# The first three steps of a fused attention and mixture-of-experts layer, reordered, with expert weight halves handled up to two steps later

**Profile.** The page is one execution under the profiler, slowest core; times in us unless marked ns, Lnnn a source line. Parts: engine busy times, 40 slices in busy tenths (PEclk is TensorE's granted clock), DMA queues, the critical chain, the costliest instruction groups (busy, mean ns, idle before and its releaser), DMA issues. The chain is left out here.

```text
span 1799.7 us, 27935 instructions
## 1 busy us (share of the span) xinstructions
PE 1726.4 (96%) x8349; PEld 1383.0 (77%) x8349; DVE 1160.0 (64%) x2282; ACT 752.9 (42%) x1299; POOL 661.6 (37%) x676
## 2 busy tenths in 40 slices
PE   5699999999999998999999999999999999999998
PEld 3477777787777886788888887888888867777776
DVE  6777676777776663455555555555555537878777
ACT  3232232233322222433333334433333358878886
POOL 2554554454544442433333443343343321111110
PEclk9799999999999999999999999999999999999999
DMA  7756777676677747545554546555444429799897
GB/s 252 248 197 215 243 226 219 232 233 197 195 204 220 248 150 221 172 150 177 173 183 169 175 166 210 178 178 181 165 164 170 173 53 192 191 248 218 217 240 191
DMA packets 149933, 352.50 MB, mean 196 GB/s; under 512 B 20476, under 2 KB 41916, under 8 KB 149824
## 3 DMA queue, kind: packets, MB, share of 16 engines
q1 hardware_dynamic: 97276, 234.52, 39.3%
q0 software_dynamic: 43968, 104.91, 22.6%
q10 hardware_dynamic: 8580, 11.64, 2.4%
HBM read 208.24 MB, written 146.70 MB: 197 GB/s over the span
## 5 line engine op out<-in xcount | busy, mean ns | idle before, releaser
L1508 POOL DMA_INDIRECT expert_rows<-res,ids_all x143 | 147.2, 1029 | 439.0 <-ACT res L1323 430.1
L1445 DVE TENSOR_REDUCE mx<-emb 128x1 f32<-128x512 f32 (+3 forms) x288 | 175.2, 642 | 102.5 <-PE emb L1230 70.2
L70 PE MATMUL egu<-w,rT_0h 128*128 x576 | 186.5, 405 | 1.3 <-DVE rT_0l L1416 1.2
L70 PE MATMUL egu<-w,rT_1h 128*128 x568 | 182.7, 403 | 0.0
L1422 DVE TENSOR_TENSOR eh<-egu,esg 128x256 f32<-128x256 f32 x143 | 60.8, 425 | 185.2 <-ACT esg L1313 170.2
L1036 POOL DMA_INDIRECT token_list<-tok,slot x128 | 126.7, 990 | 123.1 <-DVE slot L742 87.2
L1503 POOL DMA_INDIRECT rows<-xn_scratch,rows_all x137 | 133.1, 971 | 47.0 <-issue 43.1
L1313 ACT ACTIVATE esg<-egu 128x256 f32<-128x256 f32 x143 | 55.0, 384 | 197.5 <-PE egu L70 173.8
L1795 POOL DMA_DIRECT2D base<-expert_rows x32 | 41.9, 1543 | 251.3 <-DMA base<-base_scratch 231.8
L70 PEld LDWEIGHTS egu<-w,rT_0h 128*128 128x128 f32 x576 | 104.0, 190 | 22.8 <-issue 4.1
L70 PEld LDWEIGHTS egu<-w,rT_1h 128*128 128x128 f32 x568 | 101.8, 188 | 20.7 <-issue 2.4
(11 more groups left out here) (306 smaller groups left out, 4680.8 us busy)
## 6 DMA issues: line engine op xcount, KB each, us to landing
w<-expert_parts SPq DMA_DIRECT2D x64, 768.0 KB
base<-expert_rows POOLq DMA_DIRECT2D x32, 1024.0 KB, 13.0
expert_parts<-ew_h SPq DMA_DIRECT2D x32, 768.0 KB
expert_parts<-ew_l SPq DMA_DIRECT2D x32, 768.0 KB
x<-x SPq DMA_DIRECT2D x16, 1024.0 KB
xn_scratch<-xn SPq DMA_DIRECT2D x16, 1024.0 KB, 8.0
base_scratch<-xb SPq DMA_DIRECT2D x16, 1024.0 KB
base<-base_scratch SPq DMA_DIRECT2D x16, 1024.0 KB, 6.1
```

Of the source, the lines that this page charges most:

```text
L70: mm = pe.matmul(dst, w, m, start=(first and i == 0), stop=(last and i == len(terms) - 1))
L1445: dve.tensor_reduce(mx[n % 2][:, j, c:c + 1], mb[g % 2][:, 0:width], AX.X, ALU.max).then_inc(m_red, 1)
L1508: pool.indirect_dma_start(parts_d[:, :], bass.IndirectOffsetOnAxis(ap=ids_all[:, t:t + 1], axis=0), res[t % 2][:, :], None, bounds_check=2 ...
```

**Starting point.**

| | before |
|---|---|
| median of 3 runs | 1796.2 us (1794.66 to 1804.26) |
| the profiled execution | 1801.49 us, span 1799.7 us |
| TensorE (PE) busy | 1726.4 us, 96% of the span |
| VectorE (DVE) busy | 1160.0 us, 64% |
| ScalarE (ACT) busy | 752.9 us, 42% |
| GpSimd (POOL) busy | 661.6 us, 37% |
| DMA | 352.50 MB, mean 196 GB/s |

**Computes.**

```python
xn = layernorm(x)
# attention
c = (xn @ W_to_kv.T) @ W_compress.T                       # 64 columns
ch = layernorm(c) * ln_gamma + ln_beta
q = ch @ W_q_comp.T
k, v = split(ch @ W_kv_comp.T)
q, k = rope(q), rope(k)
o = softmax(causal(q @ k.T * scale)) @ v                  # over 4096 positions
z = o @ W_comp2lat.T
attn = z @ W_to_kv + z @ W_out_res.T + b_out_res
# experts
probs = softmax(xn @ router_w.T)                          # 16 experts
topk_w, topk_idx = top_k(probs, 2)
topk_w = topk_w / sum(topk_w)
shared = (silu(xn @ shared_gate_w) * (xn @ shared_up_w)) @ shared_down_w
routed = scatter_add(topk_w * ((silu(xs @ gate_w) * (xs @ up_w)) @ down_w))   # xs: the rows of each expert
out = x + attn + shared + routed
```

**Patch.** The constants are loaded in two lots: the four that the first products need, on a semaphore of their own, and the rest. ScalarE, no longer SyncE, issues the loads of the shared expert's weights, and the gate weights land in a new tile `gate_in` laid over the expert tiles, not in the tile of group 1's rows. GpSimd, not VectorE, makes the blank rows of the token list, later, in another tile, and the list is cleared in step 0; only the scatters wait for that, and VectorE no longer does. The first scatters move to step 1, those of group 1 to step 2. The shared expert's products can be issued by halves (gate or up), and steps 0 and 1 and the start of step 2 interleave them with the transposes. One expert half is handled in step 0 and one in step 1, so from step 2 on each step handles the two halves of the expert before, until step 14 and step 15, which handle three each. In each step the load of x comes behind the expert transfers. In the third stage of the work one semaphore (`q_blank`) is dropped and another is awaited in its place; that is not shown.

The diff, cut to what matters:

```diff
@@ -164,8 +164,9 @@
         xT = [[placed(f"xT_0{c}", [P, KD, GROUP], F32R, 4 * EH + i * KD * GROUP) for i, c in enumerate("hl")],
               [sb(f"xT_1{c}", [P, KD, GROUP], F32R) for c in "hl"]]
         cs = [placed(f"cs_{i}", [P, 2, GROUP], F32, 8 * EH + 2 * i * GROUP) for i in range(2)]
-        zeros = value(xT[1][1][:, :, :]).rearrange("p k t -> p (k t)")[:, 0:2 * LIST // P // 3]
         h = [sb(f"h_{c}", [P, FC, GROUP], F32R) for c in "hl"]
+        zeros = xb4[1][:, :, :].rearrange("p j d -> p (j d)")[:, 0:2 * LIST // P // 3]
+        gate_in = placed("gate_in", [P, KD, FS], F32, 0)
         ht = sb("ht", [P, GROUP])
         ew = placed("ew", [P, EH], F32, 4 * EH + 2 * KD * GROUP)
         stx = sb("stx", [P, GT, 6]); mvx = sb("mvx", [P, GT, 2]); rsx = sb("rsx", [P, GT])
...
@@ -216,17 +219,17 @@
         idx_done, listed_in, lf_done, li_done = sem("idx_done"), sem("listed_in"), sem("lf_done"), sem("li_done")
         cleared, t_hi, numbered = sem("cleared"), sem("t_hi"), sem("numbered")
 
-        loads = [(ident[:, :], ident_in), (ht[:, :], w_kv), (wcT[:, :], w_compT),
-                 (wcr[:, :, C:C + E], routerT.rearrange("(k p) e -> p k e", p=P)),
-                 (tri[:, :, :], tri_in.rearrange("a p c -> p a c")), (rt[:, :, :], route_in),
+        first_loads = [(ident[:, :], ident_in), (ht[:, :], w_kv), (wcT[:, :], w_compT),
+                       (wcr[:, :, C:C + E], routerT.rearrange("(k p) e -> p k e", p=P))]
+        loads = [(tri[:, :, :], tri_in.rearrange("a p c -> p a c")), (rt[:, :, :], route_in),
                  *((wqk[h:h + C, :], w_qk) for h in (0, C)),
                  *((gam[h:h + C, :], gamma) for h in (0, C)), *((bet[h:h + C, :], beta) for h in (0, C)),
                  (bias[:, :], b_out.partition_broadcast(P)),
                  (tile_p[:, :], tile_p_in),
                  (upto[:, :, :], upto_in), (token[:, :, :], token_in)]
-        CONSTS = 16 * len(loads)
-
-        staged = (x4[1][:, :, :], xb4[1][:, :, :], xb4[0][:, :, :])
+        FIRST_CONSTS, CONSTS = 16 * len(first_loads), 16 * len(loads)
+
+        staged = (gate_in[:, :, :], xb4[1][:, :, :], xb4[0][:, :, :])
         x_g = x.rearrange("(g j p) d -> g p j d", j=GT, p=P)
         base_g = base_d.rearrange("(g j p) d -> g p j d", j=GT, p=P)
         xn_g = xn_d.rearrange("(g j p) d -> g p j d", j=GT, p=P)
...
@@ -260,6 +263,15 @@
         def known(n, number):
             return isinstance(n, int) and n == number
 
+        def expert_halves(n):
+
+
+            if known(n, NG - 2):
+                return [(n - 1, 0), (n - 1, 1), (n, 0)]
+            if known(n, NG - 1):
+                return [(n - 1, 1), (n, 0), (n, 1)]
+            return [(n - 1, 0), (n - 1, 1)]
+
         def times(n, q):
 
 
@@ -269,8 +281,6 @@
         def _(sp):
             def load_x(n, q):
 
-                if known(n, 1):
-                    sp.wait_ge(split_done, 1)
                 after(sp, xn_done, n - 1)
                 after(sp, xb_done, n - 1)
                 hold(sp, sp_gate)
@@ -283,17 +293,43 @@
 
             def first():
                 load_x(0, 0)
+                for dst, src in first_loads:
+                    sp.dma_start(dst, src).then_inc(first_consts, 16)
                 for dst, src in loads:
                     sp.dma_start(dst, src).then_inc(consts, 16)
-                for i, (dst, src) in enumerate(zip(staged, (sh_gate, sh_up, sh_down))):
-                    sp.dma_start(dst, src.rearrange("(k p) f -> p k f", p=P)).then_inc(weights_in[i], 16)
                 load_x(1, 1)
+                load_cs(0, 0)
+                load_ew(0, 0)
                 store_xn(0)
-                load_ew(0, 0)
-                sp.wait_ge(setup, 1)
+
+            def clear_list():
+
+                sp.wait_ge(blank, 2)
                 for part in range(3):
                     sp.dma_start(list_d.rearrange("(a p c) o -> a p (c o)", a=3, p=P)[part], zeros.bitcast(I32)).then_inc(cleared, 16)
-                load_cs(0, 0)
+
+            def store_base(s, q):
+                sp.wait_ge(d_ev, 4 * s + 4)
+                hold(sp, sp_gate)
+                sp.dma_start(pick_g(base_g, s), xb4[q][:, :, :]).then_inc(st_base[q], 16)
+
+            def first_step():
+                load_cs(1, 1)
+                store_xn(1)
+                clear_list()
+                load_x(2, 0)
+                store_qkv(0, 0)
+                store_ew(0, 0)
+                load_ew(0, 1)
+
+            def second_step():
+                load_cs(2, 0)
+                load_x(3, 1)
+                store_xn(2)
+                store_ew(0, 1)
+                load_ew(1, 0)
+                store_qkv(1, 1)
+                store_base(0, 0)
 
             def load_ew(n, c):
                 after(sp, ew_lo, 2 * n + c)
...
@@ -317,26 +353,32 @@
                 sp.dma_start(pick_g(xn_g, n), xn4[:, :, :]).then_inc(st_xn, 16)
 
             def step(s, n, q):
+                if known(n, 0):
+                    return first_step()
+                if known(n, 1):
+                    return second_step()
                 if n is not None:
                     more = not known(n, NG - 1)
                     if more:
                         load_cs(n + 1, 1 - q)
-                    store_ew(n, 0)
-                    load_ew(n, 1)
+                    halves = expert_halves(n)
+                    store_ew(*halves[0])
+                    load_ew(*halves[1])
                     if more:
                         store_xn(n + 1)
-                        if not known(n, NG - 2):
-                            load_x(n + 2, q)
-                    store_ew(n, 1)
-                    if more:
-                        load_ew(n + 1, 0)
+                    for i in range(1, len(halves)):
+                        store_ew(*halves[i])
+                        if i + 1 < len(halves):
+                            load_ew(*halves[i + 1])
+                        elif more:
+                            load_ew(*expert_halves(n + 1)[0])
+                    if more and not known(n, NG - 2):
+                        load_x(n + 2, q)
                     store_qkv(n, q)
                 if n is None:
                     first_expert()
                 if s is not None:
-                    sp.wait_ge(d_ev, 4 * s + 4)
-                    hold(sp, sp_gate)
-                    sp.dma_start(pick_g(base_g, s), xb4[1 - q][:, :, :]).then_inc(st_base[1 - q], 16)
+                    store_base(s, 1 - q)
 
             def store_qkv(n, q):
                 sp.wait_ge(qk_done, n + 1)
...
@@ -468,34 +514,54 @@
                 logits(0, 0)
                 logits_back(0)
                 shared_gu(0, 0, 0)
+                shared_half(0, 0, 1, 0)
                 turn_c(0)
                 positions(0)
-                shared_gu(0, 0, 1)
+                shared_half(0, 0, 1, 1)
                 qkv(0)
-                for j in range(GT):
-                    turn(1, j)
+                turn(1, 0)
+                turn(1, 1)
+                pe.wait_ge(ht_done, 1)
+                shared_half(0, 0, 2, 0)
+                turn(1, 2)
+                turn(1, 3)
+                shared_half(0, 0, 2, 1)
 
             def second_step():
-                shared_gu(0, 0, 2)
                 logits(1, 1)
-                shared_gu(0, 0, 3)
+                pe.wait_ge(ht_done, 2)
+                shared_half(0, 0, 3, 0)
                 logits_back(1)
+                shared_half(0, 0, 3, 1)
                 shared_down(0, 0, (0, FC - 1))
                 shared_down(0, 1, (0, FC - 1))
                 turn_c(1)
                 positions(1)
-                for j in range(GT):
-                    shared_down(0, j, (FC - 1, FC) if j < 2 else (0, FC))
-                    if j == 0:
-                        qkv(1)
-                    turn(2, j)
+                shared_down(0, 0, (FC - 1, FC))
+                shared_down(0, 1, (FC - 1, FC))
+                shared_down(0, 2)
+                qkv(1)
+                shared_down(0, 3)
+                turn(2, 0)
+                turn(2, 1)
+
+            def third_start():
+
+                pe.wait_ge(d_ev, 2)
+                pe.wait_ge(t_ev, 8)
+                shared_half(1, 1, 0, 0)
+                turn(2, 2)
+                turn(2, 3)
+                shared_half(1, 1, 0, 1)
 
             def step(s, n, q):
                 if known(n, 0):
                     return first_step()
                 if known(n, 1):
                     return second_step()
-                if s is not None:
+                if known(n, 2):
+                    third_start()
+                elif s is not None:
                     shared_gu(s, 1 - q, 0)
                 if n is not None:
                     logits(n, q)
...
@@ -543,12 +609,21 @@
 
             def expert_high(n, c):
                 act.wait_ge(ew_in, 96 * n + 48 * c + 48)
+                if known(n, 0) and c == 0:
+                    act.wait_ge(split_done, 1)
```

(188 more changed lines are left out.)

**Forecast.** TensorE was taken as the bound, with idle time to give only in the first two steps. 11 + 3 + 1.7 + 2.5 = 18.2 us, less 1.5, off 1796.2 us gave 1779 us, range 1769 to 1791.

**Outcome.** Run time went down by 1.1%.

The kernel after takes 1779.11 us (median of 4, 1777.05 to 1781.08) against 1797.74 us (median of 4) of the kernel before in the same comparison: ratio 0.9887, 95% interval 0.9871 to 0.9903. Run again beside the kernel before on another occasion it took 1781.70 us against 1806.39, ratio 0.9858, interval 0.983 to 0.9885.

What follows compares the result with a forecast made beforehand.

Steps and rivals of the forecast that it cites:

- Step 1: Whole kernel: from 100 us on TensorE is hardly ever idle, so time can be saved only in the first two steps.
- a danger, 2 us lost in each of twelve steps: Slower case: x arriving later opens 2 us holes in twelve steps, 24 us in all, giving 1803 us; chance of slower 0.04.
- Step 2: TensorE's idle holes at the start: 11 of 15.8 us between 40 and 60 us, 3 of 4.5 between 80 and 90.
- Step 3: Start: holes close by deferring the second expert half, removing the clearing wait, and placing shared expert's halves between transposes.
- Step 4: First product at the start: with only four constants awaited instead of the last one, 1.7 us go.
- Step 5: TensorE's clock at the start: fewer holes give granted clock back, about 2.5 us counted.
- Step 6: Last steps: two carry three expert halves and the routed stage waits for all stores; 1.5 us taken off the gain.

**Why the prediction was right in its number, and only partly in its reasons.**

1779 us was forecast, and 1779.1 measured. That the start would be filled, and that the last steps would take something back, was right. That the number was hit to the microsecond is luck: a start counted too small and a gain left out made up for a debt counted too small.

**The main cause** is the new start, that is the new order of the engines' lists in the first steps, to which the deferral of expert halves adds. It brings the transposes of group 2's logits, a point where TensorE has done the same work in both kernels, 24.4 us earlier (112.62 to 88.20 us). Whether this is kept depends on a second change, that in each later step the load of x is issued behind the expert transfers. With x put back in front of them the kernel took 1801.6 us against 1805.05 before, ratio 0.9977, though its start was just as early (88.75 us): the thirteen steps from group 2's logits to group 15's took 539.0 us and not 518.2. With x behind them and everything else as before, the ratio was 0.9932 and these steps took 517.0 us, where the kernel before had 524.98. Both together gave 0.9887 and 0.9858 in two comparisons. So the order of x is worth 0.7 points alone and the rest of the change 0.2 alone; that both are worth more than the sum is clear of noise in the second comparison and not in the first. The traces show it plainly: moving x behind is worth 8.0 us in these steps with the old start, and 20.8 with the new one. With the new start and x in front, SyncE waited 220 us for GpSimd's addition between 90 and 630 us; an engine that issues transfers in one order had put a transfer with a late condition in front of ones that were wanted sooner.

**Step 1, that TensorE has idle time to give only in the first two steps.** This failed. The rows of those steps were read, and the later ones passed over because the page has a 9 in every slice. The thirteen steps up to group 15 still held 6.8 us (524.98 to 518.22), and 4.7 in a second execution of the kernel after. A 9 says 90% or more, not that nothing is to be had. The new place of x entered the forecast only as a danger, 2 us lost in each of twelve steps; it is worth 8.0 us in these steps by itself, so the sign was wrong.

**Step 2, the holes of the start.** 11 of 15.8 us between 40 and 60 us, and 3 of 4.5 between 80 and 90, were counted; 14.5 and 4.5 went. Up to group 2's logits TensorE's idle time fell by 19.7 us, against 15.7 counted for these holes and the first product. The reason given was partly wrong. It named the clearing of the token list as what the low part of the transposed rows waited for. The clears were issued from 27.38 us and landed at most 13.3 us after their issue, so they were done by about 43 us; VectorE came to the first low part at 58.26 us, with no idle time in front of it. What had held it was its own list: a norm that took 4.74 us for four tiles while GpSimd's addition ran, the split of the expert's second half (2.41 us waiting for ScalarE, 1.76 us of work), and the rotation of q and k behind it. Before, VectorE's timeline had:

```profile
42.46 2.88 DVE L779 TENSOR_TENSOR ew_l<-ew,ew_h 128x1536 fp32r<-128x1536 f32 x1
45.26 4.74 DVE L663 TENSOR_SCALAR xn<-x,mvx,rsx 128x512 f32<-128x512 f32 x4
...
55.26 1.76 DVE L779 TENSOR_TENSOR ew_l<-ew,ew_h 128x1536 fp32r<-128x1536 f32 x1 [2.41 <-ACT ew_h L547]
...
57.65 0.69 DVE L757 TENSOR_TENSOR qks<-t,t 128x512 f32<-128x512 f32 x1
58.26 1.28 DVE L774 TENSOR_TENSOR xT_1l<-tb,xT_1h 128x512 fp32r<-128x512 f32 x2
```

GpSimd's had at the same time:

```profile
42.45 6.80 POOL L998 TENSOR_TENSOR xb<-x,bias 128x512 f32<-128x512 f32 x4
```

In the kernel after the same norm ran without it:

```profile
35.99 1.91 DVE L742 TENSOR_SCALAR xn<-x,mvx,rsx 128x512 f32<-128x512 f32 x4
```

Four norm tiles took 1.91 us when GpSimd's addition was elsewhere, as in steps 1 to 13 of the kernel before, where they took 1.91 or 1.92 us and the addition ran at another time. The Trainium skill, SBUF — State Buffer, section Who interferes with whom, says that VectorE and GpSimd contend for one shared port pair, which is held exclusively, and counts `tensor_scalar` among the operations that can take it. This case's traces agree as far as they show it: 4.74 us beside the addition, 1.91 us without. The port itself is in no trace.

**Step 3, which part of the change opens the start.** The text named the deferral of the second expert half first. Alone, with the old order of the lists, it brought group 2's logits only 2.7 us earlier (109.92 us), and the kernel was slower by 0.45% (1813.4 us against 1805.05). With the deferral undone and the rest of the change kept, these logits came at 99.34 us, 13.3 us earlier than before, and the kernel took 1784.2 us against 1805.05, ratio 0.9877. So it is the order that carries the start, with the products standing between transposes, the first expert half out of the way of `Silu`, and GpSimd's addition moved behind the transposes. These pieces of the order were not separated from each other. Of the 24.4 us the order gives 13.3 alone and the deferral 2.7 alone; the other 8.4 come only with both.

**Step 4, the first product.** 1.7 us were counted because it no longer waits for the last constant; the transposes started 1.93 us earlier (14.65 to 12.72). Right.

**Step 5, the clock.** 2.5 us were counted. In the stretches from 40 to 60 and from 80 to 90 us the granted clock was 0.59, 0.50 and 0.64 of the full 2.4 GHz after TensorE had stood idle, and is 1.00 in all three now. Up to group 2's logits TensorE was busy 75.22 us with 333 matmuls before and is busy 70.48 with the same number, so by this count the clock gave 4.7 us, not 2.5. One reading was too low: some 2.7 us of busy time between 80 and 90 us was said to stand at the low level, and nearly all of the 5.5 us did (granted 0.50 in every stretch of 2 us from 84 to 92). With 24.4 us against the 18.2 counted for holes, first product and clock, the start was under-counted by a quarter.

**Step 6, the debt.** This term was far too small. 1.5 us were taken off for the last steps with three expert halves. The stretch from group 15's logits to the first routed product grew by 9.0 us (63.2 to 72.2), and by 11.2 in a second execution of the same kernel. The kernel before with the deferral alone had it too: 73.8 us. With the deferral undone it was 66.3, and with nothing but the place of x moved in the kernel before 67.4, so the deferral makes some 6 to 8 us of the growth, or 10.6 by itself, and 3 to 4 come without it; their cause is open.

TensorE waited 5.5 us for the looked-up token list, 0.5 before. The lookup's two gathers went out at 652.88 and 654.17 us, 4.2 us after the load of the first expert's weights had begun to be issued (648.67). Their data reached VectorE at 660.93, 8.1 us after the first gather. Before, that load was issued at 667.25, 13.1 us ahead of the lookup at 680.36, and the data reached VectorE at 684.33, 4.0 us after the first gather. All eight traces divide in this way. In the four with three halves in the last step the load went out 3.5 to 4.4 us ahead of the lookup, the data took 8.1 to 8.3 us, and TensorE waited 5.3 to 7.1 us. In the other four, which have two halves there, the load went out 13.1 to 15.8 us ahead, the data took 4.0 us in each, and TensorE waited 0.5 to 3.2 us. One of these is the kernel after with the third halves moved one step earlier: load 14.5 us ahead, data after 4.0 us, wait 1.9 us, though 10.7 us opened elsewhere. So the third half in the last step puts the load beside the lookup, and the lookup then takes twice as long.

The sum by the traces, for the start, the thirteen steps, the end of the stage and what is behind it, is then 24.4 + 6.8 - 9.0 + 2.3 = 24.5 us between the profiled spans, and 18.6 between the medians, where 18.2 - 1.5 = 16.7 was forecast from the 1796.2 us known at the time. The 2.3 us at the end are within chance; the second execution of the kernel after gives 26.0 + 4.7 - 11.2 - 0.8 = 18.7 us.

**What to carry to other kernels.**

Read the waits of the engine that issues the transfers as if it did work: a load whose buffer comes free late delays every transfer behind it in that list, and putting it last can give time by itself and decide whether a faster start is kept. A saving at the start has to be followed to the end of the stage by a mark that has the same work behind it in both kernels; here the kernel was 24 us ahead, then 31, then 22. Work put off to the last steps comes due where the next stage asks for its own transfers: here the lookup took 8.1 us and not 4.0. Moving it forward only helps where it does not step in front of something wanted sooner.

**What was unexpected.**

With the new start and x in the old place the thirteen steps took 539.0 us, 14.0 more than before the change (524.98), though nothing in the loop of steps but the number of the expert half had changed: the traces read as if the disturbance of the start, two groups' scatters behind each other on GpSimd, went on through later steps (46.2 us for one, 43.7 for the next, 45.9 for a late one, where 39.7 is the pace of after), for in each step the second expert half stands behind a load that waits for GpSimd. This was not tested by itself, and why the late step was slow was not followed to its start. The kernel before had smaller ones, the longest with the marks 43.4 and 41.0 us apart, in a pace of about 39.8.
